# First edge stage of a two-layer graph network: one-hot matrix by one three-input compare, block flag from two tensors

## The chip, the cores and the metric

The program runs on one core of a Trainium2 chip. The time is that of the device, in microseconds, from the first to the last instruction of the launch; 4623.86 us is the median of three runs of the kernel before (4620.62 to 4629.56). One more execution was profiled; its time was 4621.94 us, of which 4619.8 us are the span that the trace covers.

## The reference

Two graph layers over N = 6250 nodes of 256 features and E = 100000 edges that are sorted by their target node. The change touches the edge part of the first layer:

```
x_norm = layernorm(h);  q, k, v = x_norm @ Wq.T + bq, ...
dk = silu(edge_attr @ Wdk.T + bdk);  dv = silu(edge_attr @ Wdv.T + bdv)
attn = silu(sum(q[dst] * k[src] * dk, axis=1)) * cosine_cutoff(edge_weight)
msg  = v[src] * dv * attn[:, None]
agg  = segment_sum(msg, dst, N)
x    = x + h + agg @ Wo.T + bo
```

The second layer (typed projections, a softmax per target and relation, a typed output layer with a layer norm) is untouched.

## The kernel before

Stages follow each other: `prepare` (records and ranges of the edges), `nodes_0` (q, k, v of the first layer into DRAM tables), `edges_0` (the first edge stage), `nodes_1`, `edges_1`, `nodes_out`. Between `edges_0` and `nodes_1` all engines meet at a barrier.

Nodes are cut into blocks of GROUP = 126. `edges_0` works on chunks of 512 edges: 128 partitions with T0 = 4 edges each. A chunk belongs to one block. The number of chunks is a value on the device, so every engine runs the same loop of steps with its own program, written in `run_chunks`: a list of (lag, function), in which a function with lag 2 handles in step s the chunk s - 2. Engines meet by semaphores alone. What each engine does in step s:

- SP (the DMA queue) loads the records, the edge features and the q rows of the block of chunk s, and stores the running sum of chunk s - 5.
- POOL (GpSimd): `split_rest` of chunk s - 1 (L805, a subtraction of two tensors in SBUF, out `parts`), then `gather` of chunk s: four indirect DMAs (L794), one for each of the four edges of a partition, which fetch k and v of the source nodes into `kv`.
- ScalarE: copies the turned one-hot out of PSUM, rounds the features (`parts`, `feat_lead`, which POOL's subtraction waits for), takes the SiLU of the scores and of the gates.
- TensorE: `sum_messages` (chunk s - 3), `q_of_edges`, `edge_gates` (chunk s - 1), `turn` (chunk s, transposes the one-hot).
- VectorE, in this order: `q_times_k` (L886, chunk s - 2, one input in PSUM), `locate` (chunk s), `scores` (four product-and-sum instructions L895 with two inputs in SBUF, each with a short read of its accumulator, chunk s - 2), `one_hot` (L877, chunk s), `weights` (L910), `add_total` (L904, chunk s - 3), `messages` (four instructions L917, chunk s - 2).

`locate` has two instructions. The first (L869, `keep`) compares the first node of this chunk's block with that of the chunk before, one number per partition; `add_total` multiplies the running sum by it, so that the sum starts anew with a new block. The second (L871, `local`) subtracts the block's first node from the four target numbers of each partition. `one_hot` then compares `local` with a row of 0 to 125 (`iota`): 504 results per partition. The first node of the block, first_of(s), comes with the block's q row and is read as one float per partition.

`scores` waits, besides for the gates of ScalarE, for the semaphore `qk_ready` that `q_times_k` raises when its product is written: the two instructions of `locate` stand between them. A gather for chunk s waits only for the loads of chunk s and for the messages of chunk s - 8, so POOL runs ahead of VectorE.

Of the kernel before, what the change touches and what calls it, by code (L numbers as in the profile page):

```python
# [21 lines left out]
ALU = mybir.AluOpType  # L22
# [4 lines left out]
P = 128  # L27
# [10 lines left out]
GROUP = SUB * PER_GROUP  # L38
# [9 lines left out]
T0, T1 = 4, 3  # L48
CH0, CH1 = T0 * P, T1 * P
U = 8  # L50
# [36 lines left out]
def wait(eng, sem, item, lag=0, per=1, extra=0):  # L87

    value = item.count(lag, per, extra)
    if not (isinstance(value, int) and value <= 0):  # L90
        eng.wait_ge(sem, value)
# [8 lines left out]
def wait_slot(eng, sems, item, dmas=1):  # L100

    eng.wait_ge(sems[item.slot(item.unroll)], item.round() * (16 * dmas))
# [27 lines left out]
def chunk_steps(eng, spare):  # L130

    return eng.value_load(spare[0:1, 0:1], min_val=0, max_val=1 << 20) + MIN_STEPS


def run_chunks(eng, steps, stages):

    most = max(lag for lag, _ in stages)
    for s in range(2 * U):
        for lag, f in stages:
            if s >= lag:  # L140
                f(Item(s // U, s % U - lag, U))
    with eng.Fori(2, steps) as i:
        for u in range(U):
            for lag, f in stages:
                f(Item(i, u - lag, U))
    for e in range(most):
        for lag, f in stages:
            if e < lag:
                f(Item(steps, e - lag, U))
# [6 lines left out]
def build(nc, x, rec, edge_feat_t, node_type, w0, out):  # L156

    with ExitStack() as top:
# [9 lines left out]
        def dram(name, shape, dt=F32):  # L168
# [31 lines left out]
              "a_rel": keep("a_rel", [P, HALF, RELS, P]), "prior": keep("prior", [P, HALF, RELS])}  # L200
        c.update(w1=w1, w1_loaded=w1_loaded)
        edges_0(nc, c)

        nc.clear_and_free_semaphores(nc.allocated_since(before))
# [460 lines left out]
def edges_0(nc, c):  # L665

    sem, sems = c["sem"], c["sems"]
    w0 = c["w0"]
    with ExitStack() as ctx:
        def sb(name, shape, dt=F32):  # L670
            return ctx.enter_context(nc.sbuf_tensor(name, shape, dt))
# [11 lines left out]
        rec = [sb(f"rec{k}", [P, T0, 4]) for k in range(U)]  # L683
# [4 lines left out]
        q_blk = [sb(f"q_blk{k}", [P, Q_ROW], BF16) for k in range(U)]  # L688
        keep = [sb(f"keep{k}", [GROUP, 1]) for k in range(U)]
        kv = [sb(f"kv{k}", [P, T0, 2 * D]) for k in range(U)]  # L690
        local = [sb(f"local{k}", [P, T0]) for k in range(2)]
        hot = [sb(f"hot{k}", [P, T0, GROUP]) for k in range(4)]
        hotT = [sb(f"hotT{k}", [GROUP, T0, P], BF16) for k in range(2)]
        gates = [sb(f"gates{k}", [P, T0, 2 * D]) for k in range(2)]
# [12 lines left out]
        w_lead_ready, w_ready = sem("w_lead_ready"), sem("w_edge_ready")  # L707
        lead_ready, parts_ready = sem("feat_lead_ready"), sem("feat_parts_ready")
        loaded, gathered = sems("edge0_loaded", U), sems("kv0_gathered", U)
        local_ready, hot_ready = sem("local_ready"), sem("hot_ready")  # L710
        hotT_turned, hotT_ready = sem("hotT_turned"), sem("hotT_ready")
        gates_summed, gates_ready = sem("gates_summed"), sem("gates_ready")
        qe_ready, qk_ready, attn_ready = sem("qe_ready"), sem("qk_ready"), sem("attn_ready")
# [3 lines left out]
        LOADS = 3  # L717

        def first_of(s):
            return q_blk[s][:, PARTS * D:Q_ROW].bitcast(F32)  # L720

        with nc.Block() as block:
# [119 lines left out]
            @block.vector  # L842
            def _(dve):
                dve.memset(w_raw[R:LAST + 1, :], 0.0).then_inc(filled, 1)
                dve.memset(ones[:], 1.0).then_inc(filled, 1)
                for k in range(U):
                    dve.memset(total[k][:], 0.0).then_inc(filled, 1)
                dve.wait_ge(filled, U + 2)
                for k in range(2):

                    dve.tensor_copy(lead[k][R:LAST + 1, :], ones[:])
                dve.wait_ge(w_loaded, 48)
                dve.tensor_copy(w_lead[0:R, :], w_raw[0:R, :])
                dve.tensor_copy(w_lead[R:P, :], w_raw[0:R, :])
                dve.tensor_copy(b_lead[R:LAST + 1, :], w_raw[R:LAST + 1, :]).then_inc(w_lead_ready, 1)
                dve.wait_ge(w_lead_ready, 1)
                dve.tensor_tensor(w_rest[0:R, :], w_raw[0:R, :], w_lead[0:R, :], ALU.subtract)
                dve.tensor_copy(w_rest[R:LAST, :], b_lead[R:LAST, :])
                dve.tensor_tensor(w_rest[LAST:LAST + 1, :], w_raw[LAST:LAST + 1, :], b_lead[LAST:LAST + 1, :],
                                  ALU.subtract).then_inc(w_ready, 1)  # L860
                steps = chunk_steps(dve, c["steps0"])

                def locate(it):
                    k, s = it.slot(2), it.slot(U)
                    wait_slot(dve, loaded, it, LOADS)
                    wait(dve, total_ready, it, U)

                    last = s if isinstance(it.i, int) and it.index == 0 else it.prev().slot(U)
                    dve.tensor_scalar(keep[s][:], first_of(s)[0:GROUP], first_of(last)[0:GROUP], None, ALU.is_equal)  # L869
                    wait(dve, hot_ready, it, 2)  # L870
                    dve.tensor_scalar(local[k][:], rec[s][:, :, 1], first_of(s), None,  # L871
                                      ALU.subtract).then_inc(local_ready, 1)

                def one_hot(it):
                    wait(dve, local_ready, it)
                    wait(dve, msg_summed, it, 4)
                    dve.tensor_tensor(hot[it.slot(4)][:],  # L877
                                      c["iota"][:].rearrange("p (o n) -> p o n", o=1).to_broadcast([P, T0, GROUP]),
                                      local[it.slot(2)][:].rearrange("p (t o) -> p t o", o=1).to_broadcast(
                                          [P, T0, GROUP]), ALU.is_equal).then_inc(hot_ready, 1)  # L880

                def q_times_k(it):
                    k, s = it.slot(2), it.slot(U)
                    wait(dve, qe_ready, it)
                    wait_slot(dve, gathered, it, T0)
                    dve.tensor_tensor(qk[k][:], qe_p[:], kv[s][:, :, 0:D], ALU.mult).then_inc(qk_ready, 1)  # L886

                def scores(it):
                    k = it.slot(2)
                    wait(dve, gates_ready, it, per=T0)  # L890
                    dve.sem_inc(held, 1)
                    wait(dve, qk_ready, it)
                    dve.sem_inc(held, 1)
                    for t in range(T0):
                        ins = dve.tensor_tensor_reduce(qk[k][:, t, :], qk[k][:, t, :], gates[k][:, t, 0:D], 1.0, 0.0,  # L895
                                                       ALU.mult, ALU.add, attn[k][:, t:t + 1])
                    ins.then_inc(attn_ready, 1)

                def add_total(it):
                    k, s = it.slot(2), it.slot(U)  # L900
                    wait(dve, msg_summed, it)
                    wait(dve, stored, it, U, per=16)
                    wait(dve, total_ready, it, 1)
                    dve.scalar_tensor_tensor(total[s][:], total[it.prev().slot(U)][:], keep[s][:],  # L904
                                             sum_p[:, k, :], ALU.mult, ALU.add).then_inc(total_ready, 1)

                def weights(it):
                    k, s = it.slot(2), it.slot(U)
                    wait(dve, attn_act_ready, it)
                    dve.tensor_tensor(weight[k][:], attn_act[k][:], rec[s][:, :, 3], ALU.mult).then_inc(weight_ready, 1)  # L910

                def messages(it):
                    k, s = it.slot(2), it.slot(U)
                    wait(dve, weight_ready, it)
                    wait(dve, msg_summed, it, 2)
                    for t in range(T0):
                        ins = dve.scalar_tensor_tensor(msg[k][:, t, :], kv[s][:, t, D:2 * D], weight[k][:, t:t + 1],  # L917
                                                       gates[k][:, t, D:2 * D], ALU.mult, ALU.mult)
                    ins.then_inc(msg_ready, 1)

                run_chunks(dve, steps, ((2, q_times_k), (0, locate), (2, scores), (0, one_hot), (2, weights),
                                        (3, add_total), (2, messages)))

            @block.tensor
# [1189 lines left out]
```

## Time and profile before

| | |
|---|---|
| runs | 4623.86 us median (4620.62 to 4629.56) |
| profiled execution | 4621.94 us, span 4619.8 us |
| TensorE, VectorE, ScalarE, POOL busy | 4004.5, 4071.0, 2905.7, 3359.9 us |
| first edge stage | from about 231 to about 1680 us of the span |
| in it, L871 (`local`) | 216 instructions, 302.2 us busy, shortest 220 ns, median 1432 ns |
| in it, L877 (`hot`) | 216 instructions, 145.2 us busy, 672 ns |
| in it, L869 (`keep`) | 216 instructions, 42.9 us busy, 199 ns |

Busy time is that between an instruction's recorded start and its recorded end. On VectorE the next instruction's start is recorded a little before the end of the one ahead, so that what one instruction adds to a step is the distance from its start to the next start. An instruction that has started and then stands still counts as busy.

### The profile page before, as it was taken

What the parts mean: (1) busy time and instruction counts of PE and PEld (TensorE: products, weight loads), DVE (VectorE), ACT (ScalarE), POOL (GpSimd) and SP (SyncE); (2) the same over time, 40 slices, a digit from 0 to 9 for tenths busy, and PEclk for the clock granted to TensorE, in tenths of its full rate; (3) what the DMA queues carried; (4) which work ended last, traced back from release to release, by engine and by line L of the source; (5) the groups of instructions that cost most, each with busy time, mean ns of one, the idle gap of its engine ahead of it and who ended that gap; (6) DMA issues with size and microseconds to landing.
All of it is one profiled execution on the core that took longest, in us unless ns stands there. A gap on an engine that the chain in (4) does not pass through costs nothing. (4 is left out here: it accounts for less than half of the span.)

```text
span 4619.8 us, 112678 instructions
## 1 busy us (share of the span) xinstructions
PE 4004.5 (87%) x23424; PEld 3316.2 (72%) x23424; DVE 4071.0 (88%) x13278; ACT 2905.7 (63%) x8405; POOL 3359.9 (73%) x3824
## 2 busy tenths in 40 slices
PE   5888888888888879999789889898988888978887
PEld 2467777777777759899577777676777767757776
DVE  7789999999999975555699999999999999978998
ACT  5755555555555543333688888888888888872222
POOL 4578888888888841010688888888888888867776
PEclk9999999999999989999888888889888898888999
DMA  4687777777777766665677777777777777766664
GB/s 159 202 250 229 227 229 228 228 229 227 229 228 228 229 157 195 202 198 186 184 207 204 204 205 205 205 205 205 205 205 205 205 205 205 205 160 197 181 186 140
DMA packets 647340, 945.24 MB, mean 205 GB/s; under 512 B 215284, under 2 KB 490461, under 8 KB 646987
## 3 DMA queue, kind: packets, MB, share of 16 engines
q0 software_dynamic: 153792, 510.82, 39.7%
q1 hardware_dynamic: 493451, 433.34, 32.1%
q8 instruction: 35, 0.57, 0.1%
q14 instruction: 62, 0.51, 0.0%
HBM read 772.80 MB, written 171.02 MB: 204 GB/s over the span
## 5 line engine op out<-in xcount | busy, mean ns | idle before, releaser
L1438 POOL DMA_INDIRECT kv1c<-kv_table,rec x936 | 916.6, 979 | 297.8 <-issue 182.7
L794 POOL DMA_INDIRECT kv<-kv_table,rec x864 | 920.4, 1065 | 247.5 <-issue 230.6
L1492 ACT ACTIVATE wv<-kv1c,wv 128x64 f32<-128x64 f32 x3744 | 927.8, 334 | 2.1
L1570 DVE CUSTOM_DVE_ANT_0 masked_scores<-score_p,mask 126x384 f32<-126x384 f32 x1248 | 678.8, 544 | 7.9 <-issue 4.6
L1668 PE MATMUL sum_p<-wv,hot 128*126 128x260 f32 x1872 | 612.3, 473 | 0.9 <-ACT wv L1492 0.9
L961 PE MATMUL sum_p<-msg,hot 128*126 128x256 f32 x1728 | 431.1, 392 | 191.3 <-DVE msg L917 191.3
L1630 PE MATMUL qe_p<-qrel,hotT 126*128 126x256 f32 x1872 | 542.1, 433 | 20.2 <-ACT hotT L1470 13.8
L1427 POOL TENSOR_SCALAR hot<-iota,local 128x126 f32<-128x126 f32 x936 | 549.2, 599 | 0.2 <-issue 0.2
L961 PEld LDWEIGHTS sum_p<-msg,hot 128*126 128x126 f32 x1728 | 307.7, 188 | 278.9 <-DVE msg L917 212.3
L1630 PEld LDWEIGHTS qe_p<-qrel,hotT 126*128 126x128 f32 x1872 | 424.8, 227 | 105.4 <-ACT hotT L1470 14.1
L1668 PEld LDWEIGHTS sum_p<-wv,hot 128*126 128x126 f32 x1872 | 389.9, 223 | 85.4 <-ACT wv L1492 1.7
L831 ACT ACTIVATE attn_act<-attn 128x4 f32<-128x4 f32 x216 | 44.4, 206 | 644.2 <-DVE attn L895 644.2
L838 ACT ACTIVATE gates<-gates_p 128x512 f32<-128x512 f32 x864 | 441.8, 596 | 3.3 <-PE gates_p L943 3.2
L1524 DVE TENSOR_TENSOR qk<-qe_p,kv1c 128x768 f32<-128x768 f32 x312 | 298.6, 957 | 114.7 <-PE qe_p L1630 55.8
L942 PE MATMUL gates_p<-w_edge_lead,parts 128*128 128x512 f32 x864 | 391.2, 453 | 1.8 <-POOL parts L805 1.8
L1087 POOL DMA_INDIRECT b_kvq<-in_b_kvq,kind_col x50 | 53.5, 1071 | 445.9 <-DVE q L1211 421.8
L917 DVE SCALAR_TENSOR_TENSOR msg<-kv,weight,gates 128x256 f32<-128x256 f32 x864 | 358.9, 474 | 0.0
L943 PE MATMUL gates_p<-w_edge_rest,feat_lead 97*128 97x512 f32 x864 | 347.8, 402 | 0.0
L952 PE MATMUL qe_p<-q_blk,hotT 126*128 126x256 bf16 x2592 | 319.9, 273 | 2.8 <-ACT hotT L825 1.4
L895 DVE CUSTOM_DVE_ANT_0 qk<-qk,gates 128x256 f32<-128x256 f32 x864 | 314.7, 415 | 0.9 <-ACT gates L838 0.5
L1658 PEld LDWEIGHTS peak_p<-peak,hotT 126*128 126x128 f32 x1872 | 236.6, 193 | 102.7 <-DVE peak L1586 67.3
L1658 PE MATMUL peak_p<-peak,hotT 126*128 126x4 f32 x1872 | 263.7, 258 | 50.8 <-DVE peak L1586 41.0
(247 smaller groups left out, 10230.2 us busy)
## 6 DMA issues: line engine op xcount, KB each, us to landing
key<-segment_keys SPq DMA_DIRECT2D x312, 189.0 KB
q_blk<-q_table SPq DMA_DIRECT2D x216, 192.5 KB, 3.3
acc_table<-acc SPq DMA_DIRECT2D x312, 128.0 KB
qrel<-q_by_relation SPq DMA_DIRECT2D x312, 126.0 KB
acc_in<-acc_table SPq DMA_DIRECT2D x50, 767.8 KB
q_by_relation<-qrel SPq DMA_DIRECT2D x50, 756.0 KB
feat<-in_edge_feat_t SPq DMA_DIRECT2D x216, 128.0 KB, 3.4
agg_table<-total SPq DMA_DIRECT2D x216, 126.0 KB
```

Of the source, the lines that this page charges most:

```text
L794: pool.indirect_dma_start(kv[k][:, t, :], None, c["kv0_d"], bass.IndirectOffsetOnAxis(ap=rec[k][:, t, 0:1].bitcast(I32), axis=0)).then_inc ...
L838: act.activation(gates[k][:, t, :], gates_p[t][:], ACT.Silu).then_inc(gates_ready, 1)
L917: ins = dve.scalar_tensor_tensor(msg[k][:, t, :], kv[s][:, t, D:2 * D], weight[k][:, t:t + 1], gates[k][:, t, D:2 * D], ALU.mult, ALU.mult)
L942: pe.matmul(gates_p[t][:], parts[k][:, t::T0], w_lead[:], start=True, stop=False)
L961: ins = pe.matmul(sum_p[:, k, :], hot[it.slot(4)][:, t, :], msg[k][:, t, :], start=t == 0, stop=t == T0 - 1)
L1427: ins = pool.tensor_scalar(hot[it.slot(U)][:, t, :], c["iota"][:], local[it.slot(2)][:, t:t + 1], None, ALU.is_equal)
L1438: pool.indirect_dma_start(kv[k][:, t, :], None, c["kv1_d"], bass.IndirectOffsetOnAxis(ap=rec[k][:, t, 0:1].bitcast(I32), axis=0)).then_inc ...
L1492: ins = act.activation(wv[k][:, t, h, 0:DK], kv[s][:, t, D + h * DK:D + (h + 1) * DK], ACT.Copy, scale=wv[k][:, t, h, DK:DK + 1])
L1570: dve.tensor_tensor_reduce(junk[k][:, h, :], score_p[:, h, :], mask[it.slot(4)][:], 1.0, -BIG, ALU.add, ALU.max, top[s][:, h:h + 1]).then_ ...
L1630: ins = pe.matmul(qe_p[:, t, :], hotT[k][:, t * P:(t + 1) * P], qrel[s][:], start=True, stop=True)
L1658: ins = pe.matmul(peak_p[:, t, :], hotT[k][:, t * P:(t + 1) * P], peak[it.slot(U)][:], start=True, stop=True)
L1668: ins = pe.matmul(sum_p[:], hot[s][:, t, :], wv[k][:, t].rearrange("p h e -> p (h e)"), start=t == 0, stop=t == T1 - 1)
```

## The change

`local` and its buffers and its semaphore are gone. The one-hot is made by one instruction with three inputs: the row `iota` plus the block's first node (one number per partition) is compared with the target numbers, read with a step out of the loaded records. The flag `keep` is computed by an instruction with two tensor inputs in place of one with a tensor and a number per partition, and raises a semaphore of its own, for which `add_total` waits.

```
-        local = [sb(f"local{k}", [P, T0]) for k in range(2)]
...
-                    dve.tensor_scalar(keep[s][:], first_of(s)[0:GROUP], first_of(last)[0:GROUP], None, ALU.is_equal)
-                    wait(dve, hot_ready, it, 2)
-                    dve.tensor_scalar(local[k][:], rec[s][:, :, 1], first_of(s), None,
-                                      ALU.subtract).then_inc(local_ready, 1)
+                    dve.tensor_tensor(keep[s][:], first_of(s)[0:GROUP], first_of(last)[0:GROUP],
+                                      ALU.is_equal).then_inc(keep_ready, 1)
 
                 def one_hot(it):
-                    wait(dve, local_ready, it)
+                    s = it.slot(U)
+                    wait_slot(dve, loaded, it, LOADS)
                     wait(dve, msg_summed, it, 4)
-                    dve.tensor_tensor(hot[it.slot(4)][:],
-                                      c["iota"][:].rearrange("p (o n) -> p o n", o=1).to_broadcast([P, T0, GROUP]),
-                                      local[it.slot(2)][:].rearrange("p (t o) -> p t o", o=1).to_broadcast(
-                                          [P, T0, GROUP]), ALU.is_equal).then_inc(hot_ready, 1)
+                    dve.scalar_tensor_tensor(hot[it.slot(4)][:],
+                                             c["iota"][:].rearrange("p (o n) -> p o n", o=1).to_broadcast([P, T0, GROUP]),
+                                             first_of(s), rec[s][:, :, 1:2].to_broadcast([P, T0, GROUP]),
+                                             ALU.add, ALU.is_equal).then_inc(hot_ready, 1)
...
                 def add_total(it):
                     k, s = it.slot(2), it.slot(U)
+                    wait(dve, keep_ready, it)
...
-                run_chunks(dve, steps, ((2, q_times_k), (0, locate), (2, scores), (0, one_hot), (2, weights),
+                run_chunks(dve, steps, ((2, q_times_k), (0, same_block), (2, scores), (0, one_hot), (2, weights),
```

VectorE before, one step of the loop of the first edge stage from the messages of the chunk ahead to the one-hot (an ISA row is a score instruction L895 or the read of its accumulator):

```order
L917 SCALAR_TENSOR_TENSOR msg<-kv,weight,gates 128x256 x4
L886 TENSOR_TENSOR qk<-qe_p,kv 128x1024
L869 TENSOR_SCALAR keep<-q_blk 126x1
L871 TENSOR_SCALAR local<-rec,q_blk 128x4
L895 ISA qk,attn<-qk,gates 128x256
L895 ISA attn 128x1
...
L877 TENSOR_TENSOR hot<-iota,local 128x504
L910 TENSOR_TENSOR weight<-attn_act,rec 128x4
L904 SCALAR_TENSOR_TENSOR total<-total,keep,sum_p 126x256
```

The same stretch of VectorE's program now (line numbers are those of the changed file):

```order
L916 SCALAR_TENSOR_TENSOR msg<-kv,weight,gates 128x256 x4
L884 TENSOR_TENSOR qk<-qe_p,kv 128x1024
L868 TENSOR_TENSOR keep<-q_blk 126x1
L893 ISA qk,attn<-qk,gates 128x256
L893 ISA attn 128x1
...
L875 SCALAR_TENSOR_TENSOR hot<-iota,q_blk,rec 128x504
L909 TENSOR_TENSOR weight<-attn_act,rec 128x4
L903 SCALAR_TENSOR_TENSOR total<-total,keep,sum_p 126x256
```

One row fewer stands between the product `qk` and the first score instruction; `keep` and `hot` have changed their form and kept their places. The other engines' programs have the same rows as before.

## Rows read from the trace of the kernel before

**Rows 1.** The page: span, and busy time of each engine.
```profile
span 4619.8 us, 112678 instructions
PE 4004.5 (87%) x23424; PEld 3316.2 (72%) x23424; DVE 4071.0 (88%) x13278; ACT 2905.7 (63%) x8405; POOL 3359.9 (73%) x3824
```

**Rows 2.** Groups by line, 300 to 1650 us: busy us, mean ns | idle before.
```profile
L794 POOL DMA_INDIRECT kv<-kv_table,rec x814 | 868.3, 1067 | 218.1 <-issue 217.5 <-PE gates_p L943 0.3 <-DVE msg L917 0.3
...
L917 DVE SCALAR_TENSOR_TENSOR msg<-kv,weight,gates 128x256 f32<-128x256 f32 x812 | 337.3, 474 | 0.0
...
L871 DVE TENSOR_SCALAR local<-rec,q_blk 128x4 f32<-128x4 f32 x204 | 291.2, 1428 | 0.0
...
L805 POOL TENSOR_TENSOR parts<-feat,parts 64x512 fp32r<-64x512 f32 x204 | 261.2, 1280 | 3.6
```

**Rows 3.** Timeline of one step, all engines: start, duration (us), instruction.
```profile
704.33 1.27 POOL L805 TENSOR_TENSOR parts<-feat,parts 64x512 fp32r<-64x512 f32 x1
...
705.56 0.41 DVE L895 CUSTOM_DVE_ANT_0 qk<-qk,gates 128x256 f32<-128x256 f32 x1
705.76 1.04 POOL L794 DMA_INDIRECT kv<-kv_table,rec  x1 [0.15 <-issue]
...
706.94 0.67 DVE L877 TENSOR_TENSOR hot<-iota,local 128x504 f32<-128x504 f32 x1
...
707.11 1.32 POOL L794 DMA_INDIRECT kv<-kv_table,rec  x1 [0.30 <-issue]
...
707.53 0.15 DVE L910 TENSOR_TENSOR weight<-attn_act,rec 128x4 f32<-128x4 f32 x1
...
707.61 0.47 DVE L904 SCALAR_TENSOR_TENSOR total<-total,keep,sum_p 126x256 f32<-126x256 f32 x1
...
708.00 1.66 DVE L917 SCALAR_TENSOR_TENSOR msg<-kv,weight,gates 128x256 f32<-128x256 f32 x4
...
709.58 1.21 DVE L886 TENSOR_TENSOR qk<-qe_p,kv 128x1024 f32<-128x1024 f32 x1
...
710.05 0.63 ACT L819 CAST feat_lead<-feat 64x512 fp32r<-64x512 f32 x1
...
710.72 0.20 DVE L869 TENSOR_SCALAR keep<-q_blk 126x1 f32<-126x1 f32 x1
710.84 1.43 DVE L871 TENSOR_SCALAR local<-rec,q_blk 128x4 f32<-128x4 f32 x1
...
710.96 1.28 POOL L805 TENSOR_TENSOR parts<-feat,parts 64x512 fp32r<-64x512 f32 x1
```

**Rows 4.** Timeline of POOL, second step of the stage.
```profile
237.01 1.26 POOL L805 TENSOR_TENSOR parts<-feat,parts 64x512 fp32r<-64x512 f32 x1
...
242.19 0.95 POOL L794 DMA_INDIRECT kv<-kv_table,rec  x1 [0.30 <-issue]
243.15 1.28 POOL L805 TENSOR_TENSOR parts<-feat,parts 64x512 fp32r<-64x512 f32 x1
```

**Rows 5.** Timeline of VectorE, at the same place.
```profile
243.03 1.69 DVE L895 CUSTOM_DVE_ANT_0 qk<-qk,gates 128x256 f32<-128x256 f32 x1 [0.47 <-ACT gates L838]
```

**Rows 6.** Timelines of POOL and of VectorE in the last stage.
```profile
4458.56 0.72 POOL L1821 TENSOR_TENSOR normed<-normed,typed 126x256 f32<-126x256 f32 x1
...
4521.33 1.00 POOL L1821 TENSOR_TENSOR normed<-normed,typed 126x256 f32<-126x256 f32 x1
...
4521.26 0.48 DVE L1941 SCALAR_TENSOR_TENSOR mixed<-trans,alpha,h1o 126x256 f32<-126x256 f32 x1
```

**Rows 7.** Timeline of VectorE, last step of the stage, where `locate` no longer runs.
```profile
1672.51 1.22 DVE L886 TENSOR_TENSOR qk<-qe_p,kv 128x1024 f32<-128x1024 f32 x1 [0.78 <-DMA kv<-kv_table,rec]
1673.93 0.42 DVE L895 CUSTOM_DVE_ANT_0 qk<-qk,gates 128x256 f32<-128x256 f32 x1 [0.19 <-DVE qk L886]
```

**Rows 8.** Groups of VectorE by line and form, whole span.
```profile
L1612 DVE TENSOR_TENSOR acc<-faded,sum_p 126x260 f32<-126x260 f32 x312 | 128.8, 413 | 4.9 <-PE sum_p L1668 2.8 <-DMA acc_table<-acc 2.1
```

**Rows 9.** One line of `prepare`: duration in ns, shortest/median/longest.
```profile
L370 DVE SCALAR_TENSOR_TENSOR rec_out<-rec_in,cosine x1: 1576/1576/1576, 22.3 to 22.3; 128x800 f32<-128x800 f32 x1
```

More of the change, by code:

```diff
@@ L709, in edges_0 @@
         loaded, gathered = sems("edge0_loaded", U), sems("kv0_gathered", U)
-        local_ready, hot_ready = sem("local_ready"), sem("hot_ready")
+        keep_ready, hot_ready = sem("keep_ready"), sem("hot_ready")
         hotT_turned, hotT_ready = sem("hotT_turned"), sem("hotT_ready")
@@ L861, in _, with same_block @@
                 steps = chunk_steps(dve, c["steps0"])
-                def locate(it):
-                    k, s = it.slot(2), it.slot(U)
+                def same_block(it):
+                    s = it.slot(U)
                     wait_slot(dve, loaded, it, LOADS)
@@ L868, in locate @@
                     last = s if isinstance(it.i, int) and it.index == 0 else it.prev().slot(U)
-                    dve.tensor_scalar(keep[s][:], first_of(s)[0:GROUP], first_of(last)[0:GROUP], None, ALU.is_equal)
-                    wait(dve, hot_ready, it, 2)
-                    dve.tensor_scalar(local[k][:], rec[s][:, :, 1], first_of(s), None,
-                                      ALU.subtract).then_inc(local_ready, 1)
+                    dve.tensor_tensor(keep[s][:], first_of(s)[0:GROUP], first_of(last)[0:GROUP],
+                                      ALU.is_equal).then_inc(keep_ready, 1)
                 def one_hot(it):
-                    wait(dve, local_ready, it)
+                    s = it.slot(U)
+                    wait_slot(dve, loaded, it, LOADS)
                     wait(dve, msg_summed, it, 4)
-                    dve.tensor_tensor(hot[it.slot(4)][:],
-                                      c["iota"][:].rearrange("p (o n) -> p o n", o=1).to_broadcast([P, T0, GROUP]),
-                                      local[it.slot(2)][:].rearrange("p (t o) -> p t o", o=1).to_broadcast(
-                                          [P, T0, GROUP]), ALU.is_equal).then_inc(hot_ready, 1)
+                    dve.scalar_tensor_tensor(hot[it.slot(4)][:],
+                                             c["iota"][:].rearrange("p (o n) -> p o n", o=1).to_broadcast([P, T0, GROUP]),
+                                             first_of(s), rec[s][:, :, 1:2].to_broadcast([P, T0, GROUP]),
+                                             ALU.add, ALU.is_equal).then_inc(hot_ready, 1)
                 def q_times_k(it):
```

## The prediction

> **What bounds the kernel now.** I read the page first: over the whole span VectorE has the most busy time of the engines, 4071.0 of 4619.8 us [rows 1]. Then the groups by line inside the first edge stage. There VectorE has no idle time ahead of its instructions, and one of them is odd: L871 makes four numbers per partition and takes 1428 ns, 291.2 us in 204 steps [rows 2]. Read so, VectorE bounds the stage and the change removes a fifth of it. The same view speaks against that reading: POOL's two groups, busy and idle before together, are 868.3 + 218.1 + 261.2 + 3.6 = 1351 us of a window of 1350 us, and its idle time is put down to "issue", that is to no other engine [rows 2]. POOL is full too.
>
> The timeline of one step shows how two engines can both be full. A step lasts 6.63 us, from one start of L805 to the next (704.33 to 710.96) [rows 3]. L871 starts at 710.84 and is recorded as 1.43 us long, so it ends at 712.27; POOL's L805 starts at 710.96 and ends at 712.24 [rows 3]. L871 ends with POOL's subtraction. It is a wait that is recorded as work: VectorE stands still while POOL reads its two inputs.
>
> It goes the other way as well. In each step the second gather starts at 707.11 inside `hot` (706.94 to 707.53) and lasts 1.32 us, where a gather beside no such instruction lasts 0.95 [rows 3, 4]. The 0.37 more end at 707.48, that is 0.05 before VectorE's next start: the gather has waited for `hot`. The first gather lasts 1.04, with 0.09 lost in the same way to a score instruction [rows 3, 4]. Without these losses a step of POOL is 243.15 - 237.01 = 6.14 us [rows 4]; 6.14 + 0.09 + 0.37 = 6.60 is the measured step within 0.03. POOL sets the step now, and VectorE loses its slack in L871.
>
> Which of VectorE's instructions are stopped is the question of this change, and it is not L871 alone. A score instruction, which normally takes 0.41, took 1.69 at 243.03, beside the subtraction of 243.15 to 244.43; it went on about 0.12 before the subtraction's recorded end (243.03 + 1.28 = 244.31) [rows 3 to 5]. And POOL's L1821, 0.72 alone, takes 1.00 where L1941 started 0.07 ahead of it [rows 6]. Instructions of VectorE with two inputs in SBUF and POOL's reads stop each other; the one that comes later waits. `qk` reads one input from PSUM and runs beside POOL's last gather without loss.
>
> The Trainium skill, SBUF — State Buffer, section Who interferes with whom, speaks against the change in the same way: an instruction of VectorE with two SBUF inputs contends with a POOL instruction that reads SBUF, and so does one with a single input in a two-port mode, while one with at most one SBUF input outside those modes does not. By this rule `keep`, `hot` and the scores of the changed kernel all still meet L805; the trace agrees, with the 1.69.
>
> **The change part by part.** L871 goes, and the buffer `local` with it. Its own work is 0.22 us (the shortest of 216, in the table above); what stands in the step is 1.35 (710.84 to the next score, which in the step before began at 705.56, 1.23 after L805's start) [rows 3]. The wait does not go with it: the next instructions are scores with two inputs in SBUF.
>
> `hot` as a three-input compare: a three-input instruction takes 474 ns for 256 results [rows 2] where a two-input one takes 413 for 260 [rows 8], so 0.06 more in fixed time. From its start to the next it takes 0.59 now (706.94 to 707.53) [rows 3], then 0.65. From above it is bounded by L370, 1576 ns for 800 results with stepped inputs [rows 9]: 1.97 ns each, 0.99 us for 504. From below: 0.59, no gain. I take 0.65, since `hot` repeats each stepped number 126 times, as it does now, and L917 is nearer in kind.
>
> `keep` with two tensor inputs: between 0.08 (what `weight`, two inputs and four results, adds: 707.53 to 707.61) and the 0.12 of now (710.72 to 710.84) [rows 3]. It costs nothing either way, because of the next point.
>
> The wait that takes L871's place is that of the scores for `qk`. Now L871 hides it. Where nothing stands between, in the last steps, the first score starts 1.42 after the start of `qk` (1672.51 to 1673.93), 0.19 of it idle behind `qk`'s end [rows 7]; with `keep` alone between, it would otherwise start at 1.14 + 0.08 = 1.22 [rows 3]. So 0.20 of a new bubble opens. Everything behind on VectorE (`hot`, `weights`, `messages`) waits with it, and TensorE's sums behind `messages`.
>
> The other waits are free: `keep` of chunk s - 3 was raised three steps before `add_total` asks for it; `hot` asks for loads that `keep` has already waited for. No DMA is moved. POOL's L805 also needs ScalarE's L819, which ends at 710.68, 0.28 ahead of L805's start [rows 3]; the distance to the messages stays, so this is not late next.
>
> Now the sum of a step, from each engine's side. **VectorE**: scores 705.56 to 706.94, 1.38; `hot` 0.65; `weight` 0.08; `total` 0.39; messages 1.58; `qk` to first score 1.42 [rows 3, 7]; together 5.50. To this comes L805 once, if it begins when one VectorE instruction lets go and the next waits: 1.28 less the 0.12 that VectorE goes on earlier, less the 0.05 that the one ahead lets go earlier, 1.11. Sum 6.61. **POOL**, if L805 wins at the first score: that score goes on 0.12 before L805's end; the first gather starts 0.16 behind that end (705.60 to 705.76 [rows 3]), 0.28 behind the score's start, and waits 0.345 - 0.05 - 0.28 = 0.02 for it (1.38 / 4 = 0.345 a score). The second starts 0.28 + 0.97 + 0.30 = 1.55 behind the score's start; `hot` then lasts from 1.38 to 2.03 and lets go at 1.98: wait 0.43. So 0.45 of losses in place of 0.46, a step of 6.62.
>
> The two sums meet the 6.63 of now within 0.02. Over the 204 steps of rows 2 that is 2 to 4 us. Against the profiled execution, 4621.94 us, it gives 4618 to 4620; the median of the runs before lies 1.92 us above the profiled one, so 4621 us is what I predict for a median. VectorE's busy time, too, falls by little, the bubble of 0.20 x 204 = 41 us, since a wait for POOL counts as work wherever it stands.
>
> **The rivals.**
>
> *The semaphore costs nothing.* If the first score follows `keep` at once, VectorE's sum is 5.50 - 0.20 + 1.11 = 6.41, provided it beats L805, 0.16 ahead of it; then 0.22 x 204 = 45 us are gained: 4579 us for the median. For it: L1941 won with 0.07 of lead [rows 6]. Against it: the 0.19 of idle time in rows 7, and the score that lost with a lead of 0.12 [rows 4, 5]. The Trainium skill, VectorE: DVE Perf Modes, section The DRAIN you can't avoid, says that a semaphore after each instruction cost nothing in a chain of copies, and advises fewer instructions rather than fewer semaphores. By it this rival holds; the 1.42 of rows 7 against 1.14 says otherwise, for this chain. Chance 0.20.
>
> *POOL at its bare pace.* If the gathers miss `hot` and the scores in the new order, the step falls to 6.14: 0.49 x 204 = 100 us, 4524 us. More is not to be had, whatever VectorE saves. Against it: `hot` still lies 1.38 behind the end of L805 and the second gather still 1.55. Chance 0.09.
>
> *`hot` is longer than I say.* It stands in both sums, once as VectorE's work and once as the second gather's wait, so each ns of it is a ns of the step. At L370's pace, 0.99, the step is 6.95: 0.32 x 204 = 65 us, 4689 us. It decides from about 0.72 on, where the step is 0.05 longer than now. For it: three inputs, one stepped, one repeated, a form that the trace does not have. Against it: L917 at 474 ns. Chance 0.26, most of it between 4632 and 4655.
>
> **How the numbers follow.** The forecast has 0.45; its own range is a step of 6.58 to 6.66, 4613 to 4630. What a measurement can tell from no change is about 0.2%, 9 us, 0.045 a step. Faster beyond it: the first two rivals and a little of the forecast's edge, 0.32. Slower: the third and a little of the edge, 0.27. Within: 0.41. The range takes in the first rival and the milder part of the third, 4570 to 4650; out are POOL's bare pace and a `hot` near 0.99.
>
> **What the changed kernel's profile would show.** L871's group is gone, `hot` at 0.73 recorded and 0.65 to the next start. The wait has moved into the first scores: one or two of four of them about 1.2 us long in nearly every step, ending with L805, or L805 recorded longer by what it waits. A gap of about 0.2 between `keep` and the first score, put down to `qk`. The second gather still above 1.3 if L805 wins at the first score. POOL full, steps of 6.6. I am wrong if the scores run at 0.41 throughout and POOL's idle time stays "issue" alone with a shorter step, if the first score starts within 1.25 of `qk`, or if `hot` is above 0.80 recorded.

## The result

The changed kernel takes 4633.59 us (median of 18 runs, 4625.85 to 4645.95), the kernel before 4620.62 us (19 runs beside them, 4614.27 to 4629.56). The ratio is 1.0026, with a 95% interval of 1.0018 to 1.0034: slower by 0.26%, some 12 us, which is small but clear of the noise. The forecast was "no change". The range held the time; its likeliest case was not what happened.

The page of the changed kernel, span and busy time:

```profile
span 4628.8 us, 112621 instructions
...
PE 4010.0 (87%) x23424; PEld 3320.4 (72%) x23424; DVE 4071.2 (88%) x13062; ACT 2905.9 (63%) x8405; POOL 3371.0 (73%) x3824
```

216 instructions of VectorE are gone, one a step, and its busy time is the same to 0.2 us [rows 1]. POOL's has grown by 11.1.

The groups by line from 300 to 1650 us. Line numbers are one or two less than before from here on: L793 is the gather, L804 POOL's subtraction, L868 `keep`, L893 a score, L875 `hot`.

```profile
L793 POOL DMA_INDIRECT kv<-kv_table,rec x807 | 872.7, 1081 | 217.3 <-issue 217.2 <-DMA q_blk<-q_table 0.2
...
L868 DVE TENSOR_TENSOR keep<-q_blk 126x1 f32<-126x1 f32 x201 | 310.7, 1546 | 0.0
...
L893 DVE CUSTOM_DVE_ANT_0 qk<-qk,gates 128x256 f32<-128x256 f32 x808 | 293.0, 414 | 0.1
...
L804 POOL TENSOR_TENSOR parts<-feat,parts 64x512 fp32r<-64x512 f32 x201 | 257.5, 1281 | 3.5
...
L875 DVE SCALAR_TENSOR_TENSOR hot<-iota,q_blk,rec 128x504 f32<-128x504 f32 x202 | 148.1, 733 | 0.0
```

The odd line of before, 1428 ns for four numbers a partition [rows 2], has a successor that is odder: `keep`, 1546 ns for one number a partition. The scores are at 414, undisturbed. So the wait did not move to the scores, as forecast, but to `keep`. The mean gather has gone from 1067 to 1081 ns, 0.056 us over the four of a step, while the window holds 807 gathers in place of 814.

One step of POOL in its timeline (start, duration in us), and below it VectorE's beside it:

```profile
699.80 0.95 POOL L793 DMA_INDIRECT kv<-kv_table,rec  x1 [0.30 <-issue]
700.77 1.28 POOL L804 TENSOR_TENSOR parts<-feat,parts 64x512 fp32r<-64x512 f32 x1
702.20 1.04 POOL L793 DMA_INDIRECT kv<-kv_table,rec  x1 [0.15 <-issue]
703.54 1.39 POOL L793 DMA_INDIRECT kv<-kv_table,rec  x1 [0.30 <-issue]
...
707.45 1.29 POOL L804 TENSOR_TENSOR parts<-feat,parts 64x512 fp32r<-64x512 f32 x1
```

```profile
699.40 1.21 DVE L884 TENSOR_TENSOR qk<-qe_p,kv 128x1024 f32<-128x1024 f32 x1
700.53 1.54 DVE L868 TENSOR_TENSOR keep<-q_blk 126x1 f32<-126x1 f32 x1
701.99 0.41 DVE L893 CUSTOM_DVE_ANT_0 qk<-qk,gates 128x256 f32<-128x256 f32 x1
...
703.38 0.73 DVE L875 SCALAR_TENSOR_TENSOR hot<-iota,q_blk,rec 128x504 f32<-128x504 f32 x1
704.03 0.15 DVE L909 TENSOR_TENSOR weight<-attn_act,rec 128x4 f32<-128x4 f32 x1
```

Between two starts of L804 lie 6.68 us here; the median over the stage is 6.691, and 6.632 in the kernel before. `keep` starts at 700.53 and ends at 702.07; L804 ends at 702.05. The first score starts at 701.99, 0.06 ahead of that end. The first gather takes 1.04 as it did before, and the second 1.39 where it took 1.32 [rows 3]. By its medians, 1.385 now and 1.324 before, the second gather holds the whole loss: 0.061 us a step, 13 us in the 216 steps of the stage. The last L804 of the stage starts at 1678.2 us, before at 1666.4. The whole span is longer by 9.0 us, so the time is lost in this stage alone.

### The profile page after: what moved, and what is told of

It reads as the page before. It is cut to its first block and busy times, and to the rows that moved or that the text cites. A ratio compares the mean times of both kernels' runs of the same rounds, so it can differ in the third digit from the quotient of the medians.

```text
span 4628.8 us, 112621 instructions
## 1 busy us (share of the span) xinstructions
PE 4010.0 (87%) x23424; PEld 3320.4 (72%) x23424; DVE 4071.2 (88%) x13062; ACT 2905.9 (63%) x8405; POOL 3371.0 (73%) x3824
## 5 line engine op out<-in xcount | busy, mean ns | idle before, releaser
L793 POOL DMA_INDIRECT kv<-kv_table,rec x864 | 932.8, 1080 | 245.8 <-issue 231.8
L1086 POOL DMA_INDIRECT b_kvq<-in_b_kvq,kind_col x50 | 53.4, 1067 | 447.5 <-DVE q L1210 422.5
L868 DVE TENSOR_TENSOR keep<-q_blk 126x1 f32<-126x1 f32 x216 | 326.3, 1510 | 5.8 <-DMA q_blk<-q_table 5.8
L893 DVE CUSTOM_DVE_ANT_0 qk<-qk,gates 128x256 f32<-128x256 f32 x864 | 315.5, 417 | 1.3 <-ACT gates L837 0.7
```

The lines of the kernel that those rows point to most:

```text
L793: pool.indirect_dma_start(kv[k][:, t, :], None, c["kv0_d"], bass.IndirectOffsetOnAxis(ap=rec[k][:, t, 0:1].bitcast(I32), axis=0)).then_inc ...
```

## The experiments

Each has its ratio to the kernel before with its 95% interval, and its median step of the first edge stage. All edits are to the changed kernel unless the text says otherwise.

### The change in two parts

`hot` alone: `keep` goes back to its old form, in which one operand is a scalar per partition.

```
-  dve.tensor_tensor(keep[s][:], first_of(s)[0:GROUP], first_of(last)[0:GROUP], ALU.is_equal)
+  dve.tensor_scalar(keep[s][:], first_of(s)[0:GROUP], first_of(last)[0:GROUP], None, ALU.is_equal)
```

> The changed kernel with keep in its old form (a tensor and a number per partition); local stays gone, hot stays the three-input compare. Theory A (POOL sets the step; the first VectorE instruction with two SBUF inputs in front of L805's end inherits the wait, and where VectorE takes up again decides what the first two gathers lose): a score inherits the wait, takes up 0.12 us before the subtraction's end in place of 0.05, the first gather loses 0.02 in place of 0.09, the step falls from 6.69 to 6.62: about 4620 us, as before the change. Rival B (VectorE's own work sets the step, the longer hot is the loss): hot is still 0.06 longer, about 4633, as after. Rival C (the two-input keep costs the time by its form): 4621.

4618.91 us, ratio 0.9989 [0.9978, 0.9999], step 6.622. POOL's timeline, and VectorE's under it:

```profile
697.83 1.29 POOL L804 TENSOR_TENSOR parts<-feat,parts 64x512 fp32r<-64x512 f32 x1
699.28 0.97 POOL L793 DMA_INDIRECT kv<-kv_table,rec  x1 [0.16 <-issue]
700.55 1.39 POOL L793 DMA_INDIRECT kv<-kv_table,rec  x1 [0.30 <-issue]
```

```profile
696.46 1.22 DVE L884 TENSOR_TENSOR qk<-qe_p,kv 128x1024 f32<-128x1024 f32 x1
697.60 0.20 DVE L868 TENSOR_SCALAR keep<-q_blk 126x1 f32<-126x1 f32 x1
697.87 1.54 DVE L893 CUSTOM_DVE_ANT_0 qk<-qk,gates 128x256 f32<-128x256 f32 x1
...
699.34 0.41 DVE L893 CUSTOM_DVE_ANT_0 qk<-qk,gates 128x256 f32<-128x256 f32 x1
```

This is the step that the prediction described: the first score takes the wait, lets VectorE go on so early that the first gather loses only 0.02 (0.97), and the second gather loses its 0.44 to `hot`. The prediction's numbers for that step were 6.62 and 4621 us. The time alone does not separate theory A from rival C, which both had about 4620; the next run does.

`keep` alone, in the kernel before:

```
-  dve.tensor_scalar(keep[s][:], first_of(s)[0:GROUP], first_of(last)[0:GROUP], None, ALU.is_equal)
+  dve.tensor_tensor(keep[s][:], first_of(s)[0:GROUP], first_of(last)[0:GROUP], ALU.is_equal)
```

> The kernel before with keep alone in its two-input form; local and the two-input hot as before. Theory A: keep inherits the wait, local then runs behind it in 0.13, so the scores start 0.07 after the subtraction's end, the first gather loses 0.20 to the first score and the second 0.38 to hot: step about 6.73 to 6.75, 4640 to 4645 us, slower than the full change. Rival B: VectorE has no more work than before, about 4620. Rival C (the two-input keep is what costs the 12 us): 4633.

4649.29 us, ratio 1.0048 [1.0036, 1.0061], step 6.762. VectorE's timeline, then POOL's:

```profile
698.17 1.55 DVE L869 TENSOR_TENSOR keep<-q_blk 126x1 f32<-126x1 f32 x1
699.64 0.22 DVE L871 TENSOR_SCALAR local<-rec,q_blk 128x4 f32<-128x4 f32 x1
699.77 0.41 DVE L895 CUSTOM_DVE_ANT_0 qk<-qk,gates 128x256 f32<-128x256 f32 x1
```

```profile
698.42 1.28 POOL L805 TENSOR_TENSOR parts<-feat,parts 64x512 fp32r<-64x512 f32 x1
699.85 1.17 POOL L794 DMA_INDIRECT kv<-kv_table,rec  x1 [0.16 <-issue]
701.33 1.33 POOL L794 DMA_INDIRECT kv<-kv_table,rec  x1 [0.30 <-issue]
```

`keep` takes the wait away from `local`, which now does its own 0.13 us behind it, where L805 no longer hides it. The first score starts that much later, and the first gather, which waits for it, takes 1.17 in place of 1.04. The step is longer by the same 0.13. In the whole change `local` is gone and these 0.13 with it: `keep` then stands where `local` stood, ends with the subtraction as `local` did, and leaves the first gather its 1.04. What remains is the longer `hot`, 0.06 in the second gather. With `hot` alone this is paid for by the first gather (0.97 in place of 1.04); with `keep` as the waiting instruction it is not. By its ratio the run is 22 us slower than the kernel before, where theory A had 19 to 24 (4640 to 4645 against 4621), rival C 12 and rival B nothing. The loss is where theory A has it and a little larger, 0.22 at the first gather where 0.20 was expected.

### What sets the step: the wait in `keep`, or the gathers' waits

If POOL sets the step, the waits of the gathers are all there is to gain, and VectorE's work is free as long as it shortens `keep`'s wait alone. Two runs put that to the test: `hot` in two halves (the second gather then waits for the first half only; VectorE has one instruction more), and a useless reduction of 0.66 us ahead of `keep`, whose result nobody reads.

```
-  dve.scalar_tensor_tensor(hot[...][:], ...)
+  for t in (0, 2): dve.scalar_tensor_tensor(hot[...][:, t:t + 2, :], ...)
```

> The changed kernel with the one-hot made by two instructions of 252 results each in place of one of 504. VectorE has one fixed cost more, about 0.13 us a step. Theory A (POOL sets the step, the second gather waits for the instruction that it meets): the second gather waits for the first half alone, 0.17 in place of 0.44, step about 6.42 in place of 6.69: 4578 us. Rival B (VectorE's own work sets the step): 0.13 longer, about 4660.

```
+  dve.tensor_reduce(dead[s][:], iota broadcast to [P, T0, GROUP], AX, ALU.max)
   dve.tensor_tensor(keep[s][:], ...)
```

> The changed kernel with about 0.6 us of useless work on VectorE ahead of keep in every step: a maximum over the row iota repeated four times, one input in SBUF, 504 numbers, result not used. Theory A: keep's wait shrinks by as much, the step stays 6.69, 4633 us within 5. Rival B: 0.6 x 205, about 4755.

Theory A is that POOL sets the step, rival B that VectorE's work does. By their times both runs look like a verdict for rival B, 4664.73 us (1.0103 [1.0082, 1.0123]) and 4725.07 us (1.0225 [1.0203, 1.0247]). Their steps say the opposite. With `hot` in halves the step is 6.424, the second gather 1.12, and the stage ends 56 us earlier than in the changed kernel (last L804 at 1621.9). With the useless reduction the step is 6.692, which is no change, and the reduction came out of `keep`'s wait, as its timeline shows, VectorE's first and POOL's under it:

```profile
702.11 0.66 DVE L868 TENSOR_REDUCE dead<-iota 128x4 f32<-128x504 f32 x1
702.70 0.96 DVE L872 TENSOR_TENSOR keep<-q_blk 126x1 f32<-126x1 f32 x1
```

```profile
702.34 1.29 POOL L805 TENSOR_TENSOR parts<-feat,parts 64x512 fp32r<-64x512 f32 x1
```

0.59 us of work were added, `keep` went from 1.54 to 0.96, and it still ends with POOL's subtraction. In the first edge stage POOL sets the step. What both lost, some 90 us, they lost somewhere else, in stages whose code nobody had touched; the next runs are about that.

### Where the 90 us went

In both kernels the second edge stage is slower than in the changed one: from the first to the last of its 312 `qk` instructions pass 1975 us with the halves and 1984 with the reduction, where the changed kernel takes 1895. VectorE's waits from 2300 to 4050 us show a new first line. What sets the two kernels apart from the others is the number of VectorE's instructions ahead of that stage. With 8 steps in the loop's body and 16 peeled ahead of it, one more instruction a step puts all that follows 24 places further back. Counted in the program, the loop of the second edge stage stands at instruction 2019 of VectorE's stream in the changed kernel, at 2028 in the kernel before, and at 2043 in these two. Two runs move that loop and nothing else. The first puts 24 memsets of one element behind the first edge stage of the changed kernel; the second puts 104 of them into the kernel with `hot` in halves, which moves its loop on to 2147, 128 places behind the changed kernel's.

```
   run_chunks(dve, steps, ...)          # the first edge stage
+  for k in range(24):                  # 104 in the second run
+      dve.memset(moved[:, k:k + 1], 0.0)
```

> The changed kernel with 24 one-element memsets on VectorE between the first edge stage and what follows: no step of either edge stage does anything else than before, but the loop of the second edge stage stands 24 instructions later in VectorE's stream, at instruction 2043, where the kernels with the one-hot in halves and with the useless reduction have it (2019 in the changed kernel). Theory of the place: the first stage's step stays 6.69; in the second edge stage VectorE stands still at each of some 35 turns of its loop, for 3 to 4.4 us, while packets of the instruction queue come in (some 240 over the run in place of 63), and the whole is 4700 to 4730 us (4634, 1.5 for the memsets, and the 91 us that the kernel with the useless reduction lost behind an unchanged first stage). Rival, that the second stage's loss came from the added VectorE work or its buffers: 4634 to 4637 us, 63 packets.

> The changed kernel with its one-hot compare in two halves, and 104 one-element memsets on VectorE behind the first edge stage, so that the second edge stage's loop stands at instruction 2147, 128 instructions behind its place in the changed kernel. Theory of the place, with a place that counts in its remainder over 128 instructions: the loop's turns cost nothing again, 63 or so packets of the instruction queue, and the shorter first stage (56 us less than in the changed kernel) reaches the end: 4578 us, up to 4584 with the memsets (104 by some 0.06 us). Rival, that an added VectorE instruction in the first stage costs time later wherever the loop stands: 4665 to 4671. If the place matters but not in that way, the packets stay near 240 and the time with them.

The memsets alone: 4719.96 us, ratio 1.0213 [1.0196, 1.0230]; first stage unchanged, 6.690. The halves with their loop moved on: 4581.34 us, 0.9907 [0.9890, 0.9923], where the same kernel with the loop at 2043 took 4664.73. Both came out as the theory of the place had them. The second stage's `qk` instructions now span 1981 us with the memsets alone and 1897 with the halves moved on. VectorE's waits from 2300 to 4050 us (waited for: us in total, times, longest), first in the changed kernel and then with the 24 memsets:

```profile
DVE qk L1523 <- PE qe_p L1629: 57.2, 57, 1.9
...
DVE qk L1523 <- issue: 10.4, 21, 0.5
```

```profile
DVE qk L1526 <- issue: 133.8, 34, 5.1
DVE qk L1526 <- PE qe_p L1632: 77.4, 65, 1.9
```

34 waits, one for each turn of the loop in this window, 3.9 us each, for nothing that the program knows of. One of them in VectorE's timeline, at the branch back:

```profile
2377.47 0.16 DVE L1595 TENSOR_TENSOR drop<-old,peak 126x4 f32<-126x4 f32 x1
2381.29 0.96 DVE L1526 TENSOR_TENSOR qk<-qe_p,kv1c 128x768 f32<-128x768 f32 x1 [3.66 <-issue]
```

The DMA queues of the page point at what it is. The line of the instruction queue in the changed kernel, with the memsets, and with the halves moved on (packets, MB, share):

```profile
q14 instruction: 63, 0.51, 0.0%
```

```profile
q14 instruction: 243, 1.99, 0.1%
```

```profile
q14 instruction: 64, 0.52, 0.0%
```

180 packets of 8 KB more, and they come while this loop runs: from 2400 to 4000 us there are 156 with the memsets and none in the changed kernel or with the halves moved on. So at each turn code is fetched anew, five packets a turn, while VectorE stands still. That the code is VectorE's is concluded from the edits, which touch no other engine's program; the queue's line does not name the engine. The two kernels of the section above have 243 as well, and all others that were run 62 to 64. The Trainium skill, Runtime: NRT & Kernel Launch, section Instruction fetch mechanics, says that code is prefetched in sequence into a window of two blocks, and that a branch taken to a place outside it stops the engine for a fetch. The trace agrees with the stop for a fetch; the window of two blocks no run here shows. The price here is 3.9 us of VectorE a turn, of which about 2.4 reach the end: the ratios 1.0213 and 1.0026 lie 86 us apart, and the loop branches back 36 times. Where the boundary lies, and how large a block is, two moves do not tell.

### When POOL's claim on the shared reads begins

POOL's claim is meant here as the stretch of time in which an instruction such as `keep`, if it starts there, has to wait for POOL's subtraction to end. `keep` started 0.24 us ahead of L804's recorded start and waited all the same. In the first steps of the stage it goes further, VectorE's timeline first, then POOL's:

```profile
242.45 0.22 DVE L868 TENSOR_TENSOR keep<-q_blk 126x1 f32<-126x1 f32 x1
...
249.56 1.95 DVE L868 TENSOR_TENSOR keep<-q_blk 126x1 f32<-126x1 f32 x1
```

```profile
242.48 0.95 POOL L793 DMA_INDIRECT kv<-kv_table,rec  x1 [0.30 <-issue]
...
249.24 0.95 POOL L793 DMA_INDIRECT kv<-kv_table,rec  x1 [0.31 <-issue]
250.20 1.28 POOL L804 TENSOR_TENSOR parts<-feat,parts 64x512 fp32r<-64x512 f32 x1
```

At 249.56, 0.64 ahead of L804 and 0.32 into the fourth gather, it waits 1.95 us, to L804's end; at 242.45, as the fourth gather starts, it does not. Scores and messages beside the first three gathers of a step run at 0.41 and 0.47. One reading (theory D): L804 is taken up while the fourth gather still runs, and holds the reads from then on. The rival (E): the fourth gather itself stops `keep`. In the next run POOL waits, ahead of L804, for the `keep` that VectorE is at.

```
+  wait(pool, keep_ready, it, 0 if it.i is steps else -1); pool.sem_inc(held, 1)
   pool.tensor_tensor(parts...)
```

> The changed kernel; POOL's subtraction L804 waits in addition for the semaphore of keep of the chunk that VectorE handles beside it. It asks why keep, which starts 0.24 before the subtraction's recorded start, loses to it. Theory D (the subtraction claims its inputs when POOL takes it up behind the fourth gather, before its recorded start): keep now runs in its own 0.16 us, and the first score inherits the wait; time between 4620 and 4690 us. Rival E (the fourth gather itself stops keep in its last part): keep is still recorded as 0.25 or longer, ending with the gather.

4615.08 us, ratio 0.9985 [0.9974, 0.9996], step 6.567. VectorE, then POOL:

```profile
699.70 0.14 DVE L870 TENSOR_TENSOR keep<-q_blk 126x1 f32<-126x1 f32 x1
699.97 0.43 DVE L895 CUSTOM_DVE_ANT_0 qk<-qk,gates 128x256 f32<-128x256 f32 x1
...
700.32 1.48 DVE L895 CUSTOM_DVE_ANT_0 qk<-qk,gates 128x256 f32<-128x256 f32 x1
...
702.43 0.73 DVE L877 SCALAR_TENSOR_TENSOR hot<-iota,q_blk,rec 128x504 f32<-128x504 f32 x1
```

```profile
698.98 0.95 POOL L793 DMA_INDIRECT kv<-kv_table,rec  x1 [0.30 <-issue]
700.03 1.50 POOL L806 TENSOR_TENSOR parts<-feat,parts 64x512 fp32r<-64x512 f32 x1
701.68 0.97 POOL L793 DMA_INDIRECT kv<-kv_table,rec  x1 [0.15 <-issue]
702.95 1.03 POOL L793 DMA_INDIRECT kv<-kv_table,rec  x1 [0.30 <-PE gates_p L944]
```

`keep` starts 0.72 into the fourth gather and takes 0.14: the gather does not stop it, the subtraction waiting behind it did. The wait falls to a score again, the subtraction itself loses 0.22 to the score ahead (1.50), and the second gather comes out at 1.04, since `hot` is nearly over when it starts. That gain was not foreseen: the time lies 5 us below the lower end of what theory D had, 4620 to 4690.

### Another order of VectorE's instructions

What the second gather loses is what is left of `hot` when it starts. If `add_total` lies there, which reads one of its inputs from PSUM, it should lose nothing. Two runs put `add_total` between the scores and `hot`, in the changed kernel and in the kernel before:

```
-  (2, scores), (0, one_hot), (2, weights), (3, add_total), (2, messages)
+  (2, scores), (3, add_total), (0, one_hot), (2, weights), (2, messages)
```

> The changed kernel with add_total moved from behind weights to between the scores and hot; the same instructions, another order on VectorE. Theory A: the second gather then starts beside total, whose second tensor is in PSUM, and loses nothing in place of 0.44; the third loses about 0.03: step about 6.29, 0.40 less, about 4551 us. Rival B (VectorE's work sets the step): the work is the same, 4633.

> The kernel before with the same move of add_total. Theory A: only the first gather's 0.09 is left, step about 6.26, about 4545 us, so a little faster than the changed kernel in that order, since hot is 0.06 shorter. Rival B: 4621, as before.

4577.63 us (0.9897 [0.9882, 0.9911]), step 6.418, and 4570.25 us (0.9885 [0.9870, 0.9899]), step 6.361. Both gain, both less than expected: the second gather is at 0.95, but the third now loses 0.17 and 0.11. The timeline of the first of the two, POOL's third gather and, under it, VectorE:

```profile
699.91 1.13 POOL L793 DMA_INDIRECT kv<-kv_table,rec  x1 [0.30 <-issue]
```

```profile
699.55 0.15 DVE L909 TENSOR_TENSOR weight<-attn_act,rec 128x4 f32<-128x4 f32 x1
699.74 1.67 DVE L916 SCALAR_TENSOR_TENSOR msg<-kv,weight,gates 128x256 f32<-128x256 f32 x4
```

The messages wait for the weights right ahead of them and start 0.19 behind them, where `total` starts 0.08 behind them in the old order [rows 3] (with `total` between, the wait is hidden); so the first message is still there when the third gather comes.

The last run draws on all of it: the changed kernel with `keep` in its old form, no `local`, the three-input `hot`, and the order below, in which `total` stands where the second gather starts, and `hot` lies between the weights and the messages.

```
+  (2, scores), (3, add_total), (2, weights), (0, one_hot), (2, messages)
```

> The kernel with keep in its old form, local gone, the three-input hot, and VectorE's order changed: scores, add_total, weights, one_hot, messages. Theory A: first gather 0.02 lost, second 0 (beside total), third about 0.1 (beside a message), step about 6.28 to 6.30: 4550 to 4557 us, faster than both kernels and than the two with add_total moved. Rival B: 4633.

4534.88 us, ratio 0.9819 [0.9803, 0.9836], faster than both kernels and faster than the 4550 to 4557 expected: the third gather loses 0.05 where 0.1 was reckoned with. The group of the gathers, 300 to 1650 us:

```profile
L793 POOL DMA_INDIRECT kv<-kv_table,rec x823 | 794.9, 966 | 220.2 <-issue 219.9 <-PE gates_p L942 0.3
```

966 ns a gather, where 1067 stood [rows 2]. The step is 6.228, of a bare 6.14 [rows 4]; by its medians the four gathers take 0.97, 0.95, 1.00 and 0.95.

## Why the prediction was wrong

**What bounds the kernel** was right. POOL sets the step, and its gathers' waits are what can be gained or lost: every kernel here has the step that the lengths of its gathers and its subtraction, with the pauses between them, add up to, from 6.228 to 6.762.

**`hot` as a three-input compare** was right: 0.73 recorded as forecast, 0.66 in the median to the next start (forecast 0.65), and the second gather's wait 0.44 (0.43). The rival of a still longer `hot` did not come; the kernel is slower without it.

**The step that failed** is the sentence on `keep`: "It costs nothing either way, because of the next point." Its own work is indeed small (0.14 where nothing stops it). But with two inputs in SBUF it is itself an instruction that POOL's subtraction stops, and it is the first of them. The prediction says as much where it lists `keep` among the instructions that still meet L805, and yet in its sum it gives the wait to the first score and `keep` nothing.

What hung on that step was worth 0.07 us. A score that waits goes on 0.12 ahead of L804's end: with `hot` alone the next score starts at 699.34, a score's length of 0.345 after 699.00, and L804 ends at 697.83 + 1.29 = 699.12. That score lets go as the first gather starts (699.28), and the gather takes 0.97. Where `keep` waits, the first score starts when `keep` is through, 0.06 ahead of L804's end (701.99 and 702.05), and the first gather waits 0.07 longer for it, 1.04. With this one term put right the two gathers lose 0.09 + 0.44 = 0.53, where the forecast had 0.45 and the kernel before 0.46: the step is 6.63 + 0.07 = 6.70, where 6.62 was forecast and 6.69 is measured. So the longer `hot` costs its 0.06 as forecast, and the 0.07 that the first gather was to win back did not come. The run with `hot` alone, in which the term is as the prediction had it, gave 6.622 and 4618.91.

**VectorE's sum** of 6.61, which seemed to confirm POOL's, confirmed nothing. It counted the wait at L804 as if it were work; the run with the useless reduction shows that at least 0.59 of the step is slack. VectorE needs at most 6.10 in the changed kernel (6.69 less 0.59). Two sums that meet because one contains a wait for the other are one sum.

**The bubble behind `qk`** of 0.20 was sized right where it exists: with `hot` alone the first score starts 1.41 behind the start of `qk` (696.46 to 697.87; forecast 1.42). In the changed kernel `keep`'s wait covers it.

**VectorE's busy time** should have fallen by 41 us and did not fall at all: the bubble that was to be idle did not open, and what the removed instruction, its wait included, was recorded at went to `keep`, 310.7 us in 201 steps against 291.2 in 204.

**The rivals.** That the semaphore costs nothing is contradicted by the 1.41 with `hot` alone; in the changed kernel itself, where `keep`'s wait covers the bubble, it could not show. POOL's bare pace did not come with the change; the last run shows that it is nearly to be had, by an order in which the gathers meet no long instruction.

## What to carry to other kernels

Where two engines stop each other, go through every changed instruction, the shortest too, and ask whether it is the first of its kind to meet the other engine: the first takes the wait, and where it then lets go decides what comes behind. A busy time that ends with another engine's instruction is slack, and must not stand in a sum that is to be compared with that engine's. When an experiment's total contradicts its own stage, look at the other stages before believing either: code that is only longer can push a later loop to a place where it is fetched at every turn, and the line of the instruction queue shows it.

## What the runs showed of the hardware

- POOL's claim on the shared reads is older than its recorded start. `keep` lost to a subtraction recorded 0.24 and 0.64 us later, and ran free where the subtraction was held back by a semaphore. The Trainium skill, SBUF — State Buffer, section Who interferes with whom, says that the order of issue decides who blocks; that fits if issue is read as the moment POOL takes the instruction up behind a running gather, which the profile does not show. The order of recorded starts does not decide it.
- A gather loses only what is left, at its own start, of one VectorE instruction with two SBUF inputs, and then runs at its 0.95 whatever comes next: 0.97 to 1.17 behind a score, 1.32 to 1.39 behind `hot`, 1.12 behind half of it, 1.04 where `hot` was nearly over. Reckoned as the distance from the gather's start to 0.05 ahead of VectorE's next start, the loss comes out within 0.01 in the median of every such group of gathers in all twelve traces. Beside `total` and `qk`, which read one input from PSUM, the gathers lose nothing, though 0.17 us and more of these were left.
- A loop of VectorE that stood 24 instructions further back cost 3.9 us a turn, with no other difference, and 86 us in all; with the one-hot in halves and 104 memsets more, it stood 128 further back and cost nothing.
